# Softmax denominators of the last four units from whole fp32 sums, and of the very last from four tiles of probabilities

### What does this kernel compute?

```python
q = (h @ Wq).reshape(b, s, H, DH)
k = (h @ Wk).reshape(b, s, H, DH)
v = (h @ Wv).reshape(b, s, H, DH)
scores = jnp.einsum('bind,bjnd->bijn', q, k) * SCALE
probs = jax.nn.softmax(scores, axis=2)
attn_vec = jnp.einsum('bijn,bjnd->bind', probs, v).reshape(b, s, H * DH)
attn_out = attn_vec @ Wo
return _layer_norm(h + attn_out, gamma, beta)
...
x = x + attention(xn) + experts(xn)
```

### What was edited?

Units 28, 29, 30 and 31 join `WHOLE`, so nobody makes fp16 halves of them. Unit 30 uses the sums that DVE has made (`last_sums`). Unit 31 is not summed at all: TensorE multiplies all four tiles of `probs` by ones, eight fp32 products into one bank. With that the order of some work changes:

- in pair 15 on TensorE the denominators of unit 30 go ahead of its values, and those of unit 31 between its first and second tile of values; on DVE `normalise(30)` goes ahead of the inverse of unit 31;
- in pair 1 the turn of the next inputs goes ahead of the output share (`turn`);
- in pair 9 the table's product goes behind the first tile of values, and its copy on ScalarE behind the first guess;
- the reduce of the routing that closed pair 5 on DVE goes behind the first maximum of pair 6 (`mark(2, 1)`);
- GpSimd's third block of the last sums no longer waits for the halves.

In pair 14 the output share of pair 13 waits for `sums_split` up to unit 28, before and after; with the new `WHOLE` that count is reached with unit 27, a pair earlier.

In the diff the hunks on `exponents(b)` and `guess_inverse` are ScalarE's, those from `normalise(a - 1)` to `mark(2, 1)` DVE's, the last GpSimd's, the others TensorE's.

```diff
-        WHOLE = (0, 1, 2, 3)
+        WHOLE = (0, 1, 2, 3, HOST - 2, HOST - 1, HOST, LAST)
...
             def denominators(u):
...
-                if u in WHOLE:
-                    pe.wait_ge(sums_ready, 2 * u + 2)
+                if last(u):
+                    pe.wait_ge(probs_ready, 4 * u + 4)
+                    for kt in range(TB):
+                        for h in range(2):
+                            mm = pe.matmul(psum[DH * h:DH * h + DH, bank, :], ones[:, 0:DH], probs[:, u % 2, kt, h, :],
+                                           start=(kt == 0), stop=(kt == TB - 1))
+                elif u in WHOLE:
+                    if u == HOST:
+                        pe.wait_ge(last_sums, 3)
+                    else:
+                        pe.wait_ge(sums_ready, 2 * u + 2)
...
             def pair_products(g):
...
+                if g == 1:
+                    turn(g)
                 output_share(g - 1)
-                if 2 <= g <= 4 or g in (7, 9):
+                if 2 <= g <= 4 or g == 7:
                     pe.wait_ge(sums_split, 2 * splits(a + 1))
...
-                if g <= 3:
+                if 2 <= g <= 3:
                     turn(g)
                 if g == 7:
                     count_slots()
-                if g == 9:
-                    sum_table()
...
             def pair_values(g):
...
                 if g == END:
                     pe.wait_ge(y_kept, TILES)
-                    for kt in range(TB):
-                        values(a, kt)
                 denominators(a)
                 if g < END - 1:
                     pe.wait_ge(v_kept, slices_before(g + 1))
+                if g != END - 1:
                     for kt in range(TB):
                         values(a, kt)
+                        if g == 9 and kt == 0:
+                            sum_table()
...
                 values(b, 0)
-                values(b, 1)
+                if g < END:
+                    values(b, 1)
                 denominators(b)
+                if g == END:
+                    values(b, 1)
...
                 exponents(b)
                 if g < END - 1:
                     upper(a + 4)
-                if g == END:
-                    round_sums(a, 0)
-                    round_sums(a, 1)
-                elif a not in WHOLE:
+                if a not in WHOLE:
                     round_both_sums(a)
...
-                if g < END:
-                    guess_inverse(a)
+                guess_inverse(a)
+                if g == 9:
+                    act.wait_ge(table_summed, 1)
+                    act.activation(table[:, :], psum[0:1, extra_bank, 0:4 * GROUPS], ACT.Copy).then_inc(table_kept, 1)
...
                 normalise(a - 1)
                 if g == END:
                     experts()
-                    for u in (a, b):
-                        sums_of_last(u)
+                    sums_of_last(a)
                 if g < END:
                     for u in (a + 2, b + 2):
                         for qt in range(TB):
                             maximum(u, qt)
+                            if g == 6 and u == a + 2 and qt == 0:
+                                mark(2, 1)
...
-                if g < END:
-                    normalise(a)
+                normalise(a)
                 invert(b)
                 invert_more(b)
-                if g == END:
-                    normalise(a)
...
-                if g == 5:
-                    mark(2, 1)
...
                 if b < B - 1:
                     pool.wait_ge(out_ready, TB * b + TB)
-                if n == 2:
-                    pool.wait_ge(sums_split, 2 * splits(UNITS))
```

More of the change, by code:

```diff
@@ L139, in layer_kernel @@
         x_in = nc.alloc_sbuf_tensor_at("x_in", [P, NT, D], F32, offset=at_w_hi + 8192)
-        last_sums_16 = nc.alloc_sbuf_tensor_at("last_sums_16", [P, 2, 2, S], F16, offset=at_xt)
         of_last = nc.alloc_sbuf_tensor_at("of_last", [P, 3, S], F32, offset=at_xt + 4096)
@@ L345, in den_at @@
             return den_bank
-        def split_sums(u):
-            return last_sums_16 if last(u) else sums_16
         def guess_of(u):
@@ L515, in denominators @@
                         for h in range(2):
-                            mm = pe.matmul(psum[DH * h:DH * h + DH, bank, :], parts[:, :], split_sums(u)[:, n, h, :],
+                            mm = pe.matmul(psum[DH * h:DH * h + DH, bank, :], parts[:, :], sums_16[:, n, h, :],
                                            start=(n == 0), stop=(n == 1))
@@ L895, in round_sums @@
             def round_sums(u, h):
[L896 to L902, removed]
+                act.wait_ge(sums_ready, 2 * u + h + 1)
+                act.wait_ge(den_ready, u)
+                act.activation(sums_16[:, 0, h, :], psums[:, u % 2, h, :], ACT.Copy, scale=UP).then_inc(sums_rounded, 1)
             def round_both_sums(u):
@@ L983, in pair @@
                        .then_inc(counts_kept, 1)
-                if g == 9:
-                    act.wait_ge(table_summed, 1)
-                    act.activation(table[:, :], psum[0:1, extra_bank, 0:4 * GROUPS], ACT.Copy).then_inc(table_kept, 1)
                 if g <= 3:
@@ L1172, in lower_sums @@
                 dve.wait_ge(sums_rounded, 2 * splits(u) + h + 1)
-                of = split_sums(u)
-                dve.scalar_tensor_tensor(out=of[:, 1, h, :], in0=psums[:, u % 2, h, :], scalar=UP, in1=of[:, 0, h, :], op0=ALU.mult, op1=ALU.subtract)\
-                   .then_inc(sums_split, 1)
+                dve.scalar_tensor_tensor(out=sums_16[:, 1, h, :], in0=psums[:, u % 2, h, :], scalar=UP, in1=sums_16[:, 0, h, :],
+                                         op0=ALU.mult, op1=ALU.subtract).then_inc(sums_split, 1)
             def lower_both_sums(u):
@@ L1239, in pair @@
                             maximum(u, qt)
+                            if g == 6 and u == a + 2 and qt == 0:
+                                mark(2, 1)
                 if g < END - 1:
                     lower(a + 4)
[L1242 to L1245, removed]
+                if a not in WHOLE:
                     lower_both_sums(a)
-                if g == END:
-                    lower_sums(b, 0)
-                    lower_sums(b, 1)
                 add_share(g - 1)
@@ L1275, in pair @@
                     variances(3)
-                if b not in WHOLE and g < END:
+                if b not in WHOLE:
                     lower_sums(b, 0)
                     lower_sums(b, 1)
-                if g < END:
-                    normalise(a)
+                normalise(a)
                 invert(b)
                 invert_more(b)
-                if g == END:
-                    normalise(a)
                 for n, first in enumerate((7, 9, 12)):
```

### Where does the old version spend its time?

How to read it: one execution, slowest core, us unless ns; L and a number is a source line. 1 busy time by engine, 2 the same in 40 slices (tenths; PEclk the granted TensorE clock), 3 DMA queues, 4 the chain that set the end, 5 groups by cost and what they waited for, 6 DMA issues and landing times.

```text
span 495.2 us, 8582 instructions
## 1 busy us (share of the span) xinstructions
PE 468.1 (95%) x3006; PEld 309.7 (63%) x3006; DVE 386.6 (78%) x591; ACT 313.9 (63%) x456; POOL 369.4 (75%) x326
## 2 busy tenths in 40 slices
PE   8989999999999999999999999999999589999983
PEld 6663646666575656565666566666656359999642
DVE  5888968787878778878887888887879666666486
ACT  4664638778585858585767676766767445555651
POOL 5992586687787979587879898989898906666573
PEclk9999999999999999999999999999999989999998
DMA  8940011020200000000000101000052002221151
GB/s 262 223 75 2 1 37 50 0 86 0 73 15 1 1 3 2 1 1 1 1 11 1 34 0 34 5 28 12 24 179 69 22 12 82 80 78 56 51 162 65
DMA packets 28238, 22.79 MB, mean 46 GB/s; under 512 B 3153, under 2 KB 25239, under 8 KB 28196
## 3 DMA queue, kind: packets, MB, share of 16 engines
q1 hardware_dynamic: 25924, 18.00, 13.9%
q0 software_dynamic: 2272, 4.24, 2.6%
HBM read 14.24 MB, written 8.40 MB: 46 GB/s over the span
## 4 chain that ended last, share of the span: by engine, by line
PE 75%; DVE 11%; POOL 6%; ACT 4%; issue 4%; DVEq 0%; ACTq 0%; POOLq 0%
PE psum L481 15%; PE psum L496 15%; PE psum L460 6%; PE psum L487 5%; PE psum L528 5%; PE psum L766 3%; PE psum L448 3%; PE psum L450 2%; PE psum L449 2%; PE psum L516 2%; PE psum L741 2%; DVE sums L1174 2%; PE psum L743 2%; PE psum L742 2%; PE psum L750 2%
## 5 line engine op out<-in xcount | busy, mean ns | idle before, releaser
L926 ACT ACTIVATE probs<-psum 128x1024 f32<-128x1024 f32 x128 | 131.0, 1027 | 43.7 <-PE psum L487 37.5
L1144 DVE TENSOR_REDUCE q_top<-psum 128x2 fp32r<-128x1024 f32 x128 | 146.9, 1217 | 1.0 <-PE psum L460 0.8
L496 PE MATMUL psum<-probs,v_now 128*64 128x512 f32 x512 | 117.5, 598 | 0.0
L1494 POOL TENSOR_TENSOR psums<-probs 128x1024 f32<-128x1024 f32 x30 | 73.4, 2447 | 21.7 <-ACT probs L926 21.6
L1509 POOL TENSOR_TENSOR psums<-psums 128x512 f32<-128x512 f32 x60 | 75.8, 1284 | 2.4
L496 PEld LDWEIGHTS psum<-probs,v_now 128*64 128x64 f32 x512 | 36.9, 138 | 61.5 <-issue 56.6
L1505 POOL TENSOR_TENSOR psums<-probs 128x1024 f32<-128x1024 f32 x30 | 73.1, 2437 | 1.3 <-ACT probs L926 1.2
L481 PE MATMUL psum<-kq_hi 64*128 64x512 f32 x256 | 54.6, 421 | 2.4 <-DVE kq_lo L1135 0.9
L460 PE MATMUL psum<-kq_hi 64*128 64x512 f32 x256 | 52.2, 403 | 2.9 <-DVE inverse L1187 1.6
L1135 DVE TENSOR_TENSOR kq_lo<-psum,kq_hi 128x1024 fp32r<-128x1024 f32 x30 | 36.6, 1221 | 23.4 <-ACT kq_hi L893 23.4
L919 ACT ACTIVATE inverse<-psum 128x512 f32<-128x512 f32 x31 | 18.5, 597 | 52.3 <-PE psum L516 46.0
(11 more groups left out here) (245 smaller groups left out, 976.5 us busy)
## 6 DMA issues: line engine op xcount, KB each, us to landing
xs_sorted<-sums SPq DMA_DIRECT2D x10, 260.0 KB, 8.1
xs_in<-xs_sorted SPq DMA_DIRECT2D x10, 260.0 KB, 2.9
y_in<-ys SPq DMA_DIRECT2D x8, 256.0 KB, 4.7
x_in<-in_L_attn_h_dram SPq DMA_DIRECT2D x4, 256.0 KB, 6.0
stage<-in_L_ffn_gate_w_dram SPq DMA_DIRECT2D x8, 128.0 KB, 3.0
acc<-in_L_ffn_gate_w_dram SPq DMA_DIRECT2D x8, 128.0 KB, 3.2
stage<-in_L_ffn_up_w_dram SPq DMA_DIRECT2D x8, 128.0 KB, 3.1
acc<-in_L_ffn_up_w_dram SPq DMA_DIRECT2D x8, 128.0 KB, 3.6
```

What stands on the lines that cost most here:

```text
L496: mm = pe.matmul(o[DH * h:DH * h + DH, :], v_now[:, kt, at:at + DH], probs[:, par, kt, h, :], start=(kt == 0), stop=(kt == TB - 1))
L926: act.activation(probs[:, u % 2, kt, :, :], psum[:, bank:bank + 2, :], ACT.Exp, scale=SCALE)\
L1144: dve.tensor_reduce(tops[:, :, qt], psum[:, bank:bank + 2, :], AX.X, ALU.max).then_inc(top_ready, 1)
L1494: pool.tensor_tensor(psums[:, par, :, :], probs[:, par, 0, :, :], probs[:, par, 1, :, :], ALU.add)\
```

### How long did it take before?

| what | before |
|---|---|
| time, median of 3 runs (lowest to highest) | 496.85 us (495.59 to 498.02) |
| time of the profiled execution | 496.97 us |
| its span, first to last instruction | 495.2 us |
| PE busy | 468.1 us (95%) |
| DVE busy | 386.6 us (78%) |
| ACT busy | 313.9 us (63%) |
| POOL busy | 369.4 us (75%) |
| mean granted TensorE clock | 0.994 |

### Faster or slower?

Change in run time: -1.6%.

The changed kernel took **489.27 us**, the median of four runs (488.49 to 489.85), beside 497.44 us for the kernel before on the same chip (four runs, 495.59 to 498.26). The ratio is 0.984, with a 95% interval from 0.9806 to 0.9874. The prediction was 489.1 us, range 487.3 to 491.3.

What follows compares the result with a forecast made beforehand. TensorE held 75% of the chain, so only its standstills, or another engine ending the chain, would pay. Terms 5.35 + 0.9 + 1.1 + 0.37 = 7.7 us off 496.97 gave 489.25, less 0.12 for the median: 489.1 us, range 487.3 to 491.3.

Steps and rivals of the forecast that it cites:

- Pair 14: Units 28 and 29 whole: no waits for halves, second expert tile starts at 396.5 against 401.87, 5.35 us earlier.
- The lower bound of 3.7: Pair 14's smallest predicted gain, in us, if the clock falls as before; the upper bound was 5.5.
- The 1.6 us that I took for a fall: Pair 14: predicted price of a clock fall, from 3.78 us busy at 0.57 against 1.00.
- The last pair: Units 30 and 31: TensorE runs 13 product pairs without pause, `o_last` products start 0.9 us earlier; bounds 0.4 to 1.2.
- Pair 6: Reduce behind the first maximum: DVE's idle 1.40 us goes, less the reduce's 0.28, gaining 1.1 us; bounds 0 to 1.40.
- Pair 9: Maxima no longer queue behind the table's product, which goes between values: 0.37 us gained; bounds 0 to 0.4.
- Pair 1: Turn of next inputs ahead of the first output share: nothing gained, or less than 0.5 us without DVE's wait.
- A: Rival: POOL becomes the bound in pairs 6 to 9, giving back 1.1 and 0.37 us: 490.6 us; chance 0.12.
- B: Rival: clock falls in pair 14's new 1.3 us pause, losing 1.6 of the 5.35 us: 490.7 us; chance 0.08.
- C: Rival: both DVE copies wait out a POOL add, unit 29's denominators 2.2 us later: 491.3 us; chance 0.04.
- D: Rival, slower: clock falls in pair 14's pause and stays low into the expert stage, 514 us at worst named; chance 0.02.
- The low end of the range: 487.3 us, from upper bounds summing to 8.5, so 488.35, and runs up to 1.2 us off their median.

Runs made afterwards that it cites:

- the filled wait: Kernel before, with five pairs of unread fp32 products filling TensorE's 4.87 us wait before unit 29's denominators: 496.39 us, ratio 0.9999.
- the run alone: Kernel before with only the moves in pair 1 (turn) and pair 9 (table's product and its copy): 496.62 us, ratio 0.9995.
- the second run: Kernel before with only the small reduce of the routing moved behind the first maximum of pair 6: 495.81 us, ratio 0.9969.

### Why was the prediction right?

The sum was 7.7 us, the span of the profiled execution shrank by 7.2. That the median came within 0.2 us of the forecast is therefore partly luck: it lies 0.5 us below the execution that was profiled. By its steps:

**Pair 14: right, 5.29 for 5.35.** Its parts too: unit 29's denominators start 4.63 us earlier, measured from the values of unit 28, where the sum had 4.57 (the pause is 1.10, not 1.3); the clock's part is 4.65 - 3.52 = 1.13 us by the filled wait; the whole sum gives back 0.46. 4.63 + 1.13 - 0.46 = 5.30. The 5.29 hangs on the execution of before that was traced: the same code took 19.19 to 20.27 us in four traces (before, pair 6, the last pair, pairs 1 and 9 alone), so 5.13 to 6.21 more than after's 14.06. The lower bound of 3.7 is the case that the clock falls. It fell behind pauses of 2.60, 3.77, 4.45 and all those of 4.85 to 4.87 us, and not behind those of 1.10 to 1.14 (four traces). The 1.6 us that I took for a fall lies within the 0.95 to 2.15 measured.

**The last pair: mechanism right, 0.67 for 0.9.** The term was mis-sized in the row of products. `L541` was to follow the end of 13 pairs, 11.14 us behind the share; it started 11.31 behind it: 0.05 for the first pair (0.91, not 0.857), 0.11 before L541 itself. The rest is rounding: the step's own numbers, 485.95 + 1.0, give 0.85. DVE's queue and the inverse were not in the way, as said.

**Pair 6: mechanism right, 1.28 for 1.1.** The mis-sized term is the reduce. I took its 0.28 us off the idle 1.40, as if it were new on DVE's path. It stood there before too: its slot, from its start to the normalisation's, was 0.20 us. The path lost 1.40 + 0.20, less the 0.09 that the normalisation now takes to start behind the inverse, and got back the slot between two maxima, 180.42 to 180.61, so 0.19: 1.32. TensorE's side gives nearly the same: its wait of 1.09 us and the 0.17 by which one product overlaps the end shown of the one before are 1.26, and in after it goes on there without a pause.

**Pair 9: wrong, nothing for 0.37.** The failed step is "268.74 - 268.37 = 0.37 us". The table's product did not leave TensorE, it moved from one place on the path to another, between two tiles of values, where it takes 0.23 us. I had asked what it waits for and not where its own time goes. Another 0.09 went to the start: the denominators start 0.15 us behind the end of the halves (267.34 against 265.97 + 1.22), where the table's product had started 0.06 behind it (268.37 against 267.09 + 1.22). That leaves 0.05; the run alone shows 0.01 at unit 20.

**Pair 1: right, nothing.**

Against the sum, pair 14 is off by -0.06, the last pair by -0.23, pair 6 by +0.18 and pair 9 by -0.37: 7.72 - 0.48 = 7.24. The start's -0.15 is nearly balanced by 0.11 of drift in pairs 1 to 13. The low end of the range does not follow from its own numbers: 488.35 - 1.2 is 487.15, not 487.3.

**The rivals.** A fell with the second run. B did not come in the changed kernel and did in the ones with longer pauses. C is real, and its chance hung on a phase I had not looked at. In every one of the 14 traces DVE's first copy ends at the end of an add on GpSimd, in after at 389.90 against 387.36 + 2.52 = 389.88. The first copy took 0.27 to 0.96 us in them, and the second 1.34 in one, according to when it was issued; in the changed kernel it was issued 0.5 us before the add's end, and the guess that it holds up came at about the same moment. The 0.48 and 0.16 of the earlier trace rows, which I held against C, were already such a wait. D did not come: the stretches at the lower clock in the middle of the kernel lasted 3.4 or 6.8 us.

The Trainium skill (SBUF — State Buffer, Terms) says that VectorE and GpSimd arbitrate for one port pair, held for a whole instruction, while the loser fully blocks. The 1.34 us of the copy, to the end of the add, agree with it.

### What carries over to other kernels?

A small product moved out of a wait still costs its own time where it lands, unless another wait covers it there; ask of each moved instruction both what it waits for and where its own slot goes. A pause of the tensor engine has two prices, its length and the clock behind it, so a pause behind which one profile shows full speed is still a risk: behind the same 2.15 us the clock stayed up in four traces and fell in one. And a tiny copy on the vector engine, queued ahead of a step on the critical path, can cost as much as a GpSimd add beside it (here 1.34 us in place of 0.16): look where that add ends, or put the copy behind the step.

### What did the runs show of the hardware?

- Behind the same wait of 2.15 or 2.16 us in the last pair the granted clock was 1.00 in four traces (before and the runs of pair 14, pair 6, pairs 1 and 9 alone) and 0.67 in one (the filled wait), at a price of 1.41 us.
- A fall of the clock in pair 14 cost between 0.95 and 2.15 us: the stretch from unit 29's fp16 denominators to the second tile took 4.47, 4.65, 5.13, 5.56 and 5.67 us (pairs 1 and 9 alone, before, pair 6 alone, the last pair alone, unit 29 split), and 3.52 with the clock up. The price goes with the time at the lower clock behind the start of these denominators: 2.85, 3.22, 4.18, 5.18 and 5.44 us, so 0.33 to 0.40 us for each us of it. The whole stretch at the lower clock lasted 3.4 us in the first two and 6.8 in the other three, where it began earlier, within the wait. Why it was one or the other stays open. The windows of before and of pair 6 alone:

```profile
397.03:400.43 3.40, 3.21 (x10) 1.27 (x12) 1.43 (x4) 2.06 (x3) 0.00 (x0) 0.50 0.00 0
392.12:398.90 6.78, 4.16 (x12) 1.26 (x12) 4.46 (x5) 2.51 (x3) 1.92 (x2) 0.50 0.03 8
```

- The two levels show in the first products behind a fall: the whole denominators took 1.98 us at 0.50 and 1.08 at 1.00.
- The start of the kernel, 32 us long, varied by 1.5 us between executions; why was not looked into.
